# Rearranging the first and the last layer's side work in an eight-layer linear-attention kernel

**Profile.** How to read it: one execution, slowest core, us unless ns; L and a number is a source line. 1 busy time by engine, 2 the same in 40 slices (tenths; PEclk the granted TensorE clock), 3 DMA queues, 4 the chain that set the end, 5 groups by cost and what they waited for, 6 DMA issues and landing times.

```text
span 951.8 us, 18996 instructions
## 1 busy us (share of the span) xinstructions
PE 880.8 (93%) x5782; PEld 750.3 (79%) x5782; DVE 765.2 (80%) x2692; ACT 701.6 (74%) x1097; POOL 275.6 (29%) x300
## 2 busy tenths in 40 slices
PE   3799999999999999999999999999999999997690
PEld 2578888888888888888888888888888888776460
DVE  3877888887987888887887888887888888898466
ACT  2688887878787887778887878778787888774221
POOL 4132223322232222322321223212331222444322
PEclk9899999999999999999999999999999999997765
DMA  4200100010000100010001000010000000000002
GB/s 144 71 1 1 41 1 21 2 40 2 5 15 13 26 1 20 0 39 1 19 1 21 18 1 20 0 39 1 19 0 0 0 1 2 1 1 16 9 0 89
DMA packets 22456, 16.67 MB, mean 18 GB/s; under 512 B 3980, under 2 KB 18296, under 8 KB 22392
## 3 DMA queue, kind: packets, MB, share of 16 engines
q1 hardware_dynamic: 21528, 15.41, 5.8%
q10 hardware_dynamic: 864, 0.59, 0.2%
HBM read 13.89 MB, written 2.10 MB: 17 GB/s over the span
## 4 chain that ended last, share of the span: by engine, by line
PE 77%; DVE 12%; issue 5%; SPq 3%; DMA 1%; ACT 1%; POOL 1%; DVEq 0%; POOLq 0%; ACTq 0%
PE down_ps L703 20%; PE q_ps L653 6%; PE small_ps L642 5%; PE q_ps L635 5%; PE att_ps L672 5%; PE k_ps L629 4%; PE up_ps L697 4%; PE up_ps L695 4%; PE up_ps L696 4%; PE t_ps L679 3%; PE t_ps L619 2%; PE att_ps L661 1%; PE small_ps L647 1%; DVE st L910 1%; PE small_ps L656 1%
## 5 line engine op out<-in xcount | busy, mean ns | idle before, releaser
L703 PEld LDWEIGHTS down_ps<-w_use,hid 128*128 128x128 f32 x2048 | 250.7, 193 | 30.9 <-issue 30.8
L703 PE MATMUL down_ps<-w_use,hid 128*128 128x128 f32 x2048 | 261.6, 276 | 0.0
L951 POOL TENSOR_TENSOR res_att<-z_tm,g_att 128x512 f32<-128x512 f32 x64 | 81.5, 1274 | 451.0 <-DVE mv L916 450.9
L803 ACT ACTIVATE hid<-up_ps 128x512 f32<-128x512 f32 x192 | 114.9, 599 | 22.6 <-PE up_ps L697 7.1
L910 DVE BATCH_NORM_STATS2 st<-h 128x6 f32<-128x128 f32 x512 | 105.5, 279 | 2.2
L828 ACT ACTIVATE den<-q_ps,den_eps_col 128x512 f32<-128x512 f32 x64 | 43.9, 687 | 60.9 <-PE q_ps L653 60.7
L869 ACT ACT_TABLE_LOAD x64 | 82.1, 1283 | 1.2
L885 ACT ACT_TABLE_LOAD x64 | 82.1, 1283 | 1.1
L958 POOL TENSOR_TENSOR res_ffn<-z_tm,g_ffn 128x512 f32<-128x512 f32 x64 | 81.2, 1269 | 0.0
L695 PE MATMUL up_ps<-z_hi,w_hi 128*128 128x512 f32 x192 | 80.7, 421 | 0.0
L933 DVE TENSOR_SCALAR z_tm<-h,rstd,shift 128x128 f32<-128x128 f32 x256 | 76.4, 361 | 2.3
(11 more groups left out here) (185 smaller groups left out, 1799.9 us busy)
## 6 DMA issues: line engine op xcount, KB each, us to landing
raw_w<-in_L_attn_W SPq DMA_DIRECT2D x15, 256.0 KB, 4.8
bias_bc<-in_L_attn_c SPq DMA_DIRECT2D x8, 256.0 KB, 4.5
out_y<-gate_tm SPq DMA_DIRECT2D x8, 256.0 KB, 2.0
x_tm<-in_L_attn_x SPq DMA_DIRECT2D x3, 512.0 KB, 7.4
raw_g<-in_L_attn_g SPq DMA_DIRECT2D x14, 64.0 KB
x_tm<-in_L_attn_x SPq DMA_DIRECT2D x2, 256.0 KB, 3.2
bias_bc<-in_L_attn_bk SPq DMA_DIRECT2D x8, 64.0 KB, 2.9
bias_bc<-in_L_attn_bq SPq DMA_DIRECT2D x8, 64.0 KB, 2.6
```

Source lines behind the costliest of these rows:

```text
L703: last = nc.tensor.matmul(down_ps[:, t, :], hid[:, j, t * P:(t + 1) * P], w2_use[:, j, :], start=False, stop=(j == FC - 1 and t == TT - 1))
L803: nc.scalar.activation(hid[:, j, :], up_bank[j], ACT.Gelu).then_inc(s["gelu"], 1)
```

**Starting point.**

- time, median of 3 runs: 952.72 us (951.99 to 953.05)
- the profiled execution's own time, its span: 953.52 us, 951.8 us
- mean granted TensorE clock: 0.961
- TensorE busy, share of the span: 880.8 us, 93%
- VectorE busy: 765.2 us, 80%
- ScalarE busy: 701.6 us, 74%
- GpSimd busy: 275.6 us, 29%
- chain that ended last, by engine: PE 77%, DVE 12%, issue 5%, SP queue 3%

**Computes.**

```
xn = layernorm(x)
# branch 1: 8 layers, then a final norm
for p in layers:                              # 16 heads, F = 512
    q, k = phi(h @ wq + bq), phi(h @ wk + bk) # phi = elu + 1
    v = h @ wv + bv
    att = (q (k^T v)) / (q . sum(k) + 1e-6)   # per head
    h = ln(h + att @ wo + bo, g1, be1)
    h = ln(h + gelu(h @ w1 + c1) @ w2 + c2, g2, be2)
s = ln(h, gf, bef)
# branch 2: one expert of 8 for each sequence
z     = ln(xn, ln_g, ln_b)
probs = softmax(batch_norm(mean(z, rows)) @ Wr + br)
idx, gate = argmax(probs), max(probs)
y = (relu(z @ W_down[idx] + b_down[idx]) @ W_up[idx] + b_up[idx]) * gate
out = x + s * silu(y)
```

**Change tried.** It has five parts.

- Final norms. Before, layer 7's second norm and the final norm each were: mean times reciprocal deviation, one minus that, one VectorE pass, and then two full-width multiply and add passes with the gain and bias (on GpSimd for sequences 0 to 5, on VectorE for 6 and 7). Now each norm is two fused VectorE passes per tile, `(h - mean) * g` and `(that) * rstd + b`.
- Experts. They go in the order of sequences 7 to 0. Two are computed around unit 63 and gated with `tanh` (in the gelu table) as `0.5 * g * u * (1 + tanh(0.5 * g * u))`; six come after it, with the silu. The relu moves from VectorE to ScalarE, up-projections use more banks, and each waits for its own expert's weights.
- Router. All of branch 2's normalised inputs are ready by the end of layer 6, and logits, softmax and argmax are in periods 0 to 2 of layer 7 instead of 4 to 6.
- Layer 0's rows. Biases come in as a single row and are added by TensorE through a one-row matmul, not as a broadcast to 128 partitions; `W1`'s split reads PSUM directly and comes behind the mask of the attention blocks; the GpSimd work on rows does not wait for `Wo` and `W2`.
- Semaphores and store order follow from this.

```diff
+        def pe_fold_att_first(pe):
+            pe.wait_ge(s["const_ready"], CONSTS_EARLY)
+            pe.wait_ge(s["raw_a0"], 3 * 16)
+            nc.tensor.matmul(up_ps[1][:, 0:3 * D], centre[:, :], raw_att[:, :, :].rearrange("p a d -> p (a d)"),
+                             start=True, stop=False)
+            pe.wait_ge(s["raw_b0"], 3 * 16)
+            nc.tensor.matmul(up_ps[1][:, 0:3 * D], mean_f32[0:1, :], b_row[0:1, 0:3 * D],
+                             start=False, stop=True).then_inc(s["xa_ps"], 1)
...
+        def act_expert_tanh(act, i):
+            w = EXPERTS[i]
+            act.wait_ge(s["e_up"], i + 1)
+            if i == 0:
+                act.wait_ge(s["gate_bc_ready"], 2)
+            nc.scalar.activation(gate_tm[:, w, :, :], e_up_bank[i], ACT.Tanh,
+                                 scale=half_gate[:, w:w + 1]).then_inc(s["gate_t"], 1)
+
+        def dve_expert_gate(dve, i):
+            w = EXPERTS[i]
+            dve.wait_ge(s["gate_t"], i + 1)
+            nc.vector.scalar_tensor_tensor(gate_tm[:, w, :, :], gate_tm[:, w, :, :], 1.0, e_up_bank[i],
+                                           ALU.add, ALU.mult).then_inc(s["gate_a"], 1)
...
-        def final_h(ns, engine, w):
-            engine.wait_ge(s["z2n"], TT * (UNITS - SEQS + w + 1))
-            engine.wait_ge(s["fin_bias"], 2)
-            ns.tensor_tensor(z_tm[:, w], z_tm[:, w], fin_bc[:, 0, :].unsqueeze(1).to_broadcast([P, TT, D]), ALU.mult).then_inc(fin_h[w], 1)
-            engine.wait_ge(fin_h[w], 1)
-            ns.tensor_tensor(z_tm[:, w], z_tm[:, w], fin_bc[:, 1, :].unsqueeze(1).to_broadcast([P, TT, D]), ALU.add).then_inc(fin_h[w], 1)
...
+        def dve_last_affine(dve, p, w):
+            dve.wait_ge(s["rstd_s"], p)
+            if w == 0:
+                dve.wait_ge(s["fin_in"], 4 * 16)
+            else:
+                dve.wait_ge(s["z2n"], TT * (FIRST_LAST + w))
+            for t in range(TT):
+                nc.vector.scalar_tensor_tensor(last_t[:, t, :], h2[:, t, :], mv[:, TT + t, 0:1], fin_bc[:, 0, :],
+                                               ALU.subtract, ALU.mult).then_inc(s["last_c"], 1)
+            dve.wait_ge(s["last_c"], TT * (w + 1))
+            for t in range(TT):
+                nc.vector.scalar_tensor_tensor(z_tm[:, w, t, :], last_t[:, t, :], rstd[:, TT + t:TT + t + 1], fin_bc[:, 1, :],
+                                               ALU.mult, ALU.add).then_inc(s["z2n"], 1)
...
+                pool_rows(pool, 0)
+                pool_row_att(pool, 0, False)
+                pool.wait_ge(s["raw_wo0"], 16)
...
                 last = UNITS - 1
-                pe_period(pe, L, 0, lambda: pe_expert_down(pe, 0))
+                pe_up(pe, last - 1, UNITS)
+                pe_expert_down(pe, 0)
                 pe_expert_down(pe, 1)
+                pe_down_bias(pe, last - 1)
+                pe_down(pe, last - 1, (0, 1))
                 pe_expert_up(pe, 0)
+                pe_down(pe, last - 1, (2,))
+                pe_z1_transpose(pe, last, UNITS)
+                pe_expert_up(pe, 1)
+                pe_down(pe, last - 1, (3,))
                 pe_up(pe, last, UNITS)
-                pe_expert_down(pe, 2)
-                pe_expert_up(pe, 1)
-                pe_expert_down(pe, 3)
                 pe_down_bias(pe, last)
                 pe_down(pe, last, range(FC))
-                for b in range(2, SEQS):
-                    pe_expert_up(pe, b)
-                    if b + 2 < SEQS:
-                        pe_expert_down(pe, b + 2)
+                pe_expert_down(pe, 2)
+                pe_expert_down(pe, 3)
+                for i in range(2, SEQS):
+                    pe_expert_up(pe, i)
+                    if i + 2 < SEQS:
+                        pe_expert_down(pe, i + 2)
...
-                dve_period(dve, L - 1, 0, None, None, lambda: dve_zf(dve, L - 1, (0, 1)))
-                dve_period(dve, L - 1, 1)
-                dve_period(dve, L - 1, 2, None, None, lambda: dve_zf(dve, L - 1, (2, 3)))
-                dve_period(dve, L - 1, 3)
-                dve_period(dve, L - 1, 4, None, lambda: dve_batch_norm(dve))
-                dve_period(dve, L - 1, 5, None, lambda: dve_logits(dve))
-                dve_period(dve, L - 1, 6)
+                dve.wait_ge(s["const_ready"], CONSTS)
+                dve_period(dve, L - 1, 0, None, lambda: dve_batch_norm(dve))
+                dve_period(dve, L - 1, 1, None, lambda: dve_logits(dve))
+                dve_period(dve, L - 1, 2)
                 dve_route(dve)
-                dve_period(dve, L - 1, 7, None, lambda: dve_gate_bc(dve))
+                dve_period(dve, L - 1, 3, None, lambda: dve_gate_bc(dve))
+                for b in range(4, SEQS):
+                    dve_period(dve, L - 1, b)
...
+                p, last = UNITS, UNITS - 1
+                dve_h1(dve, last)
+                dve_stats_of(dve, h1, 0, s["h1_s"], p, "st1_s")
+                dve_stats_of(dve, h2, TT, s["h2_s"], p - 2, "st2_s")
+                dve_final_stats(dve, 4)
+                dve_aggr_of(dve, 0, "st1_s", "mv1_s", p - 1)
+                dve_aggr_of(dve, TT, "st2_s", "mv2_s", p - 3)
+                dve_aggr_of(dve, 2 * TT, "st3_s", "mv3_s", 4)
+                dve_shift(dve, p, True, False, False)
+                dve_norm1(dve, p, last)
+                dve_last_affine(dve, p, 5)
+                dve_z1_lo(dve, last)
+                dve_final_affine(dve, p, 4)
+                dve_h2(dve, p - 2, 0)
```

More of the change, by code:

```diff
@@ L149, in build @@
             z1n t1_ps z1hi_s z1lo_s up gelu down z2n
-            fin_in fin_bias fin_n out_sent""".split()
+            fin_in last_c fin_c fin_n out_sent""".split()
         s = {n: sem(n) for n in names}
-        fin_h, fin_a, fin_gated, y_ready = ([sem(f"{n}{w}") for w in range(SEQS)]
-                                            for n in ("fin_h", "fin_a", "fin_gated", "y_ready"))
+        fin_gated, y_ready, expert_in = ([sem(f"{n}{w}") for w in range(SEQS)]
+                                         for n in ("fin_gated", "y_ready", "expert_in"))
         LOADS_A, LOADS_B = 8 * 16, 8 * 16
[L157 to L161, removed]
         def row(v, l, n):
@@ L182, in load_b @@
             sp.dma_start(raw_rows[:, R_C2, :], row(c2, l, 2)).then_inc(s["raw_b"], 16)
[L183 to L188, removed]
+            sp.dma_start(raw_g[:, 0, :], row(g2, l - 1, P)).then_inc(s["raw_b"], 16)
+            sp.dma_start(raw_rows[:, R_BE2P, :], row(be2, l - 1, 2)).then_inc(s["raw_b"], 16)
         def dve_affines(dve, l):
@@ L263, in pool_rows @@
         def pool_rows(pool, l):
-            pool.wait_ge(s["raw_b"], loaded_b(l))
+            if isinstance(l, int) and l == 0:
+                pool.wait_ge(s["raw_r0"], 4 * 16)
+            else:
+                pool.wait_ge(s["raw_b"], l * LOADS_B)
             r = l * 6
@@ L349, in build @@
         gate_bc = sb("gate_bc", [P, SEQS])
+        half_gate = sb("half_gate", [P, SEQS])
+        last_t = sb("last_t", [P, TT, D])
+        fin_t = sb("fin_t", [P, TT, D])
         CONSTS, CONSTS_EARLY = 18, 7
@@ L432, in tile_mean, with zf_job @@
             return mv_x[:, bass.ds(b * TT + t, 1), 0:1].rearrange("p b d -> p (b d)")
+        def zf_job(b):
+            if isinstance(b, int) and b == SEQS - 1:
+                return 1
+            return 0 if isinstance(b, int) and b == 0 else b + 1
         def dve_zf(dve, b, tiles):
@@ new lines, in build, with by_tile @@
+        EXPERTS = tuple(reversed(range(SEQS)))
+        TANH = 2
+        small_flat = small_ps[:, :, :].rearrange("p a b -> p (a b)")
+        e_down_bank = (q_ps[:, :], small_flat, small_flat, q_ps[:, :], small_flat, q_ps[:, :], small_flat, q_ps[:, :])
+        def by_tile(bank):
+            return bank.rearrange("p (t d) -> p t d", d=D)
+        e_up_bank = (att_ps[:, :, :], by_tile(q_ps[:, :]), by_tile(t_ps[:, :]), k_ps[:, :, :], by_tile(up_ps[1][:, :]),
+                     by_tile(up_ps[0][:, :]), att_ps[:, :, :], by_tile(t_ps[:, :]))
@@ L551, in pe_expert_down @@
+        def pe_expert_down(pe, i):
+            w = EXPERTS[i]
+            pe.wait_ge(expert_in[w], 64)
+            if i == 0:
                 pe.wait_ge(s["den_sb"], UNITS)
-            if b == 1:
+            elif i == 1:
                 pe.wait_ge(s["kvo_sb"], UNITS)
[L554 to L568, removed]
-                pe.wait_ge(s["z1lo_s"], UNITS)
-            elif b == 1:
-                pe.wait_ge(s["h1_s"], UNITS)
+            elif i == 2:
+                pe.wait_ge(s["e_hid_s"], 2)
+            elif i == 3:
+                pe.wait_ge(s["gate_a"], 2)
+            else:
+                pe.wait_ge(s["e_hid_s"], i - 1)
@@ new lines, in pe_expert_down, with act_expert_relu @@
+            nc.tensor.matmul(e_down_bank[i][0:HID, :], ew_down[:, w, :], zf_fm[:, w, :], start=True, stop=True).then_inc(s["e_down"], 1)
+        def act_expert_relu(act, i):
+            w = EXPERTS[i]
+            act.wait_ge(s["e_down"], i + 1)
+            if i >= 2:
```

(181 more changed lines are left out.)

193 lines of the change are left out of this document (79 added, 114 removed).

**Outcome.** New time over old: 0.9669, so faster.

The changed kernel takes 919.27 us (median of 4 runs, 918.29 to 920.52) against 952.36 us (median of 4 runs, 945.64 to 953.05). The ratio is 0.9669 with a 95% interval of 0.9623 to 0.9715: 33 us faster. The profiled execution after took 918.29 us, its span is 916.2 us.

A forecast was written before the change was run, and what follows sets the result against it. TensorE sets the pace between the ends; the change acts where it is not the limit, and VectorE becomes the limit of the end. 952.7 - 4 (head) - 7 (up to unit 63) - 13 (after) = 929 us, range 918 to 941.

The forecast's parts named there:

- the wait that the forecast named for TensorE: Up to unit 63: TensorE stands 9.4 us in one piece for expert weights; routing three to four periods sooner removes it.
- the head: Before the first attention: rows no longer wait for Wo or a broadcast bias, W1 split behind the block mask; 4 us off.
- the stretch up to the end of unit 63: From 820 us, 89.65 us long: the 9.4 us weight wait goes, fused norms cost some 9 us, other VectorE work leaves; 7 us off.
- dearer norms: VectorE: two fused passes replace one of 1.02 us, about 1.1 us more per norm, 17 us for 16, some 9 by unit 63.
- The end behind unit 63: Last 42.15 us: six experts remain while VectorE does about 20 us of norms, gates and residuals; about 29 us, 13 less.
- VectorE becomes the limit of the end: From 820 us: VectorE's work stays near 95.8 us, so it becomes the limit of the end.
- The strongest way to the other side: Longer VectorE periods, last units in series behind ScalarE's work, early weights gaining nothing: 956 us; any slower result given 0.05.
- longer periods: VectorE's periods 59 to 63, with two fused norms each, grow by 2.2 us and more beyond TensorE's.

**Why the prediction was near, and where its steps were off.**

The forecast was 929 us, 23.7 us faster; measured were 919.3 us and 33 us. The direction was right and so was the wait that the forecast named for TensorE, the main cause; of its three terms two were too small and one was too large. The two gains taken too small lacked some 12 us together (2.4 in the head, 9.9 in the stretch up to the end of unit 63); the third, taken 2 us too large, hid a little of that, which was luck.

**The main cause: the wait for the experts' weights, 13 to 15 us.** The kernel before finished routing in period 62 of 64, and only then could 32 small loads be issued, from 862.4 to 887.8 us. TensorE stood 9.4 us for them, ran at half clock behind them, and the routing operations stood in a period in which VectorE was busy 14.85 of 16 us (846 to 862 us). Putting only the router back made the changed kernel 13.2 us slower (932.45 us) with a 12.1 us wait in TensorE's order; moving only the router in the old kernel made that one 14.7 us faster (936.97 us). These two runs show that the wait was the cause, and not that only an earlier router removes it. The kernel before made its first expert wait for all 32 loads; the four of that expert, sequence 0's, were issued by 864.7 us, and TensorE came to it at 879.5 us. The changed kernel waits for each expert's own four, but wants first the expert whose loads are issued last. Separate waits with experts and loads in the same order, and the router left late, were not tried.

**The stretch up to the end of unit 63: forecast 7 us, measured 16.9** (the lead grew from 7.6 us at unit 60 to 24.5 us). This is the step that failed most. It took the 9.4 us wait, and set against it 9 us for dearer norms, since two fused passes replace one of 1.02 us. Two of its terms were mis-sized. The first is the wait. From unit 60's attention to the first expert behind unit 63, the traces took 93.48 us with the router put back and 78.40 us in the changed kernel, 15.1 us more; in the old kernel 95.25 us, and 84.07 us with the router sooner, 11.2 us less. That is the wait with the half clock and the routing operations around it. The second is the cost of the fused norms. With them alone in the old kernel, the time from unit 59's attention to unit 63's grew by 1.3 us (from 60.93 to 62.23), seven norms in all. The pass of 1.02 us was read where GpSimd was idle; in layer 7 GpSimd ran the affine passes in the same microseconds. The timeline of VectorE before, at 854 us:

```profile
854.29 3.19 DVE L1031 TENSOR_SCALAR z_tm<-z_tm,rstd,shift 128x128 f32<-128x128 f32 x4
```

and GpSimd's in the same microseconds:

```profile
854.46 1.32 POOL L1023 TENSOR_TENSOR z_tm<-z_tm,fin_bc 128x512 f32<-128x512 f32 x1 [4.95 <-DVE z_tm L940]
855.85 1.30 POOL L1025 TENSOR_TENSOR z_tm<-z_tm,fin_bc 128x512 f32<-128x512 f32 x1
```

Four tiles took 3.19 us there and 1.11 us at 932.9 us. With only the fused norms in the old kernel, the two passes took 2.28 us for the same tiles, GpSimd's busy time from 798 to 862 us fell from 29.31 to 10.00 us, and VectorE's stayed (57.16 and 57.40 us). The Trainium skill, SBUF — State Buffer, section "Who interferes with whom", says that VectorE and GpSimd share one pair of SBUF ports, held by one of them for a whole instruction. The trace agrees in kind, by 3.19 against 1.11 us.

**The head: forecast 4 us, measured 6.4 at the first attention and 8.0 at the third.** The chain was read rightly, from the last weight load through GpSimd's row operations to the first attention. With GpSimd made to wait for Wo and W2 again, and nothing else undone, the kernel took 922.0 us, 2.7 us more, and the first attention began at 17.85 us, against 21.37 before and 14.94 after. So the wait was worth 2.9 us of the 6.4, and W2's load, sooner and faster with fewer bias bytes ahead of it, 3.5, which the forecast did not count. This split holds with the single-row biases in place; the old kernel with only the wait gone was not tried. The other 1.6 us are no gain of the change. In the profiled execution before, TensorE ran at 1.2 GHz behind its first attention; in that of the old kernel with only the fused norms, whose head is the same, it was back at 2.4 GHz after some 4 us (granted 0.68 and 0.89 from 21.1 to 36 us). The timeline of TensorE, first before, then with the fused norms:

```profile
26.94 2.08 PE L653 MATMUL q_ps<-q_phi,blk 128*128 128x512 f32 x2 [0.52 <-DVE blk L993]
...
26.24 1.12 PE L655 MATMUL q_ps<-q_phi,blk 128*128 128x512 f32 x2 [0.74 <-DVE blk L996]
```

There unit 2's attention began at 47.63 us, and at 47.44 us in the old kernel with only the router moved, not at 49.74. Against these two the changed kernel leads by 5.9 and 5.7 us. What the later W1 split gave was not tried by itself.

**The end behind unit 63: forecast 13 us, measured 11.1** (42.15 us to 31.0; forecast 29). It held within 2 us, with its reason only in part: VectorE was to have about 20 us of work there and was busy 26.75 us. Two experts ahead of unit 63's feed-forward, which were to leave six, gave nothing: with all eight behind it the kernel took 919.48 us. With the last reciprocal deviations put back behind all silus on ScalarE it took 921.42 us, 2.2 us more; but TensorE's experts then kept the full clock and ended 12.2 us sooner, so what that order is worth at the same clock is open. The profiled executions with the experts at the full clock show some of the rest: from the first expert behind unit 63 to the end took 36.9 us in the old kernel with only the router moved, so with the old norms, and 32.17 us in the old kernel with only the fused norms, 4.7 us. These kernels differ in the router too, and in run time the fused norms alone were within the measurement (0.9962 to 1.0017), so 4.7 us is a reading and not a proof. How the remainder splits between relus on ScalarE, more PSUM banks, the order of the stores and the granted clock (0.52 before, 0.60 after) stays open.

**VectorE becomes the limit of the end: right.** Its work was forecast to stay near 95.8 us; it is 93.0 us, now in 104.0 us of time and not 131.8. The chain of waits after, in its last stretch, is VectorE's norms one behind the other, and then its gates and residuals:

```profile
884.52 1.06 DVE last_t L1082 x4
885.65 0.23 issue
885.88 0.87 DVE z_tm L1086 x3
886.75 1.06 DVE fin_t L1094 x4
```

The strongest way to the other side, the last units in series behind dearer norms (956 us), did not come. The periods from unit 60 to 63 did lose a little: unit 61's attention followed unit 60's by 15.28 us and not 14.21, as the forecast of longer periods had it. The last one made it good: from unit 62's to 63's took 15.91 us and not 17.95, the router being gone from there.

**What to carry to other kernels.**

Loads whose address is computed on the chip start only when it is known, and many small ones are issued one after the other: count their issue time (here 3.2 us for each expert's four, 25 us in all) and place the computation that far ahead of the first use, plus slack; look too whether the first use waits for more of the loads than its own. Read what an operation costs from the stretch in which it runs: the same VectorE pass was 1.1 us with GpSimd idle and 3.2 us beside it, so moving elementwise work back to VectorE in fewer passes can be nearly free. When one engine bounds the end, moving the other engines' work about there, as with the early experts, brings nothing; test each such part alone before it is kept.

**What the runs showed of the hardware that was not expected.**

- GpSimd stretches VectorE's fused passes too. In the changed kernel with the last reciprocal deviations behind all silus, four took 2.66 us at 907.03 us, while GpSimd ran full-width passes, and 1.14 us elsewhere. In the changed kernel a VectorE product over 128x512 took 1.75 us beside GpSimd and 0.68 us without it.
- TensorE's clock in the experts' stage differs between executions and kernels. Before it was 0.52 behind 909.65 us, and the two matmuls of an expert's down-projection took 1.97 us; in the old kernel with only the fused norms TensorE ran at 2.4 GHz there and the same took 1.07 us. In the changed kernel it fell to 1.2 GHz behind a wait of 3.8 us for ScalarE at 889 to 893 us. The Trainium skill, TensorE: Matmul & The Clock Gate, part 1, says that the slow level is the default and that activity lifts it. The trace before agrees, by the two matmuls of an expert's down-projection right behind the 9.4 us wait, which took 1.97 us, and the next such two, at 896.01 us, which took 1.07 us.
- A load's time depends on its neighbours: W2's 256 KB landed in 7.71 us with the broadcast biases ahead of it and in 5.87 us without them.
